# Products that nobody reads in five idle stretches of TensorE, in a two-layer gated cross-attention block with routed experts

**Profiler page.** One profiled execution on the slowest core, in us unless ns is written; L12 is line 12 of the kernel. 1 busy time (PEld: TensorE's weight loads), 2 busy tenths in 40 slices (PEclk: granted clock), 3 DMA queues, 4 the chain that ended last, 5 costly groups with the idle time before them and its releaser, 6 DMA issues. The chain is left out here.

```text
span 752.8 us, 15996 instructions
## 1 busy us (share of the span) xinstructions
PE 595.1 (79%) x5555; PEld 531.4 (71%) x5555; DVE 550.4 (73%) x1173; ACT 351.3 (47%) x873; POOL 250.6 (33%) x253
## 2 busy tenths in 40 slices
PE   4559999799524888888885699998681899999950
PEld 3239999699522777777784599997581689999940
DVE  5958898568996699999974478887558675545437
ACT  2256776523125444444432565655255455565620
POOL 2436777700200000000001266666200475555520
PEclk9999999989955899999997899999755899999985
DMA  8020000030000000000000000000195122222229
GB/s 230 2 64 1 3 2 3 2 116 0 1 0 0 1 1 0 0 0 0 0 0 1 1 2 2 2 3 2 40 374 202 50 84 79 78 77 77 68 75 303
DMA packets 27631, 36.66 MB, mean 49 GB/s; under 512 B 4024, under 2 KB 22265, under 8 KB 27438
## 3 DMA queue, kind: packets, MB, share of 16 engines
q1 hardware_dynamic: 23822, 25.56, 10.5%
q0 software_dynamic: 3744, 10.23, 4.3%
HBM read 26.47 MB, written 9.31 MB: 48 GB/s over the span
## 5 line engine op out<-in xcount | busy, mean ns | idle before, releaser
L948 POOL TENSOR_TENSOR rstd<-mv,eps_col 128x16 f32<-128x16 f32 (+2 forms) x6 | 1.3, 210 | 277.6 <-DVE mv L472 277.6
L978 POOL TENSOR_TENSOR p_lo<-prob,p_hi 128x616 f16<-128x616 f32 x64 | 87.2, 1362 | 5.1
L972 POOL CAST p_hi<-prob 128x616 f16<-128x616 f32 x64 | 44.6, 697 | 68.5 <-ACT prob L1101 68.5
L1029 POOL DMA_INDIRECT y_rows<-rn,dst_row x39 | 43.2, 1108 | 54.4 <-DVE rn L897 53.1
L1101 ACT ACTIVATE prob<-prob 128x616 f32<-128x616 f32 x64 | 46.0, 718 | 32.4 <-DVE prob L575 32.3
L1109 ACT ACTIVATE pT<-ps 128x512 f32<-128x512 f32 (+1 forms) x96 | 46.8, 522 | 26.9 <-PE ps L1440 26.5
L575 DVE TENSOR_TENSOR prob<-ps,smax 128x308 f32<-128x308 f32 x128 | 55.3, 474 | 2.2
L1025 POOL DMA_INDIRECT xin<-x_rows,src_row x39 | 38.3, 982 | 52.6 <-DVE dst_row L864 41.0
L461 DVE CAST ehT_hi<-ehid 128x512 fp32r<-128x512 f32 x39 | 16.6, 426 | 52.9 <-ACT ehid L1331 52.8
L570 DVE TENSOR_REDUCE smax<-ps 128x8 f32<-128x616 f32 x64 | 50.6, 790 | 0.2 <-PE ps L1356 0.2
L1354 PE MATMUL ps<-wgu_hi,fxT_hi 128*128 128x352 f32 x128 | 45.0, 352 | 7.1 <-ACT fxT_lo L1215 7.1
(11 more groups left out here) (282 smaller groups left out, 2037.8 us busy)
## 6 DMA issues: line engine op xcount, KB each, us to landing
el_w<-in_L_ffn_W_dram SPq DMA_DIRECT2D x16, 512.0 KB, 9.9
eh_w<-y_rows SPq DMA_DIRECT2D x16, 256.0 KB, 6.0
x_sb<-in_x_dram SPq DMA_DIRECT2D x4, 512.0 KB, 8.5
x_rows<-rn SPq DMA_DIRECT2D x4, 512.0 KB, 9.8
out_dram<-x_sb SPq DMA_DIRECT2D x16, 128.0 KB, 3.5
stage<-in_L_xattn_W_dram SPq DMA_DIRECT2D x2, 512.0 KB, 3.9
eb<-in_L_ffn_b_dram SPq DMA_DIRECT2D x1, 1024.0 KB, 10.3
w<-in_L_ffn_w_down_dram SPq DMA_DIRECT2D x1, 704.0 KB, 7.5
```

Of the source, the lines that this page charges most:

```text
L972: pool.tensor_copy(p_hi[:, t % 2, c], prob[:, t % 2, c]).then_inc(s["hi"], 1)
L978: pool.tensor_tensor(p_lo[:, t % 2, c], prob[:, t % 2, c], p_hi[:, t % 2, c], ALU.subtract).then_inc(s["lo"], 1)
L1029: pool.indirect_dma_start(y_rows, bass.IndirectOffsetOnAxis(ap=dst_row[:, j:j + 1], axis=0), ey[:, j % YRING], None) .then_inc(y_out[j % Y ...
```

**Starting point.**

| | us |
|---|---|
| three runs | 751.41, 754.19, 754.39 (median 754.19) |
| profiled execution | 754.52, of which the span is 752.8 |
| TensorE busy | 595.1 (79% of the span) |
| VectorE busy | 550.4 (73%) |
| ScalarE busy | 351.3 (47%) |
| GpSimd busy | 250.6 (33%) |
| mean granted clock of TensorE | 0.903 |

**Task.**

```python
x = x + tanh(g_xattn[0]) * L0_xattn(layernorm(x), ctx)   # 16 heads of 16, then relu(out @ W1 + b1) @ W2 + b2
x = x + tanh(g_ffn[0])   * L0_ffn(layernorm(x))          # 256 -> 704 gated SiLU, inputs and weights rounded to 4 bits
x = x + tanh(g_xattn[1]) * L1_xattn(layernorm(x), ctx)   # the same attention, with Wo behind it
x = x + tanh(g_ffn[1])   * L1_ffn(layernorm(x))          # 8 experts 256 -> 512 -> 256, the best 2 for each token
```

**Patch.** A helper `keep_warm(bank, count)` issues `count` products of `ones_b` with `ones_b` read four times over, 512 columns each, into a bank of `ps` that the next real product there starts anew. It is called at five places: 6 between adding to `bar` and waiting for it at barrier 2; 10 behind barrier 4 ahead of tile 0's transposes of the FFN, and 4 ahead of tile 1's; 10 between adding and waiting at barrier 6; 10 ahead of the first gathered tile's transposes, with 1 more behind these. At the two barriers the two lines of `barrier` are written out, with the fillers between them.

```diff
@@ -1493,8 +1493,15 @@
                 for k in range(-3, TILES + 2):
                     step(k)
 
+            def keep_warm(bank, count):
+                for _ in range(count):
+                    pe.matmul(ps[:, bank].rearrange("p (a n) -> p a n", a=4), ones_b[:, :], bcast(ones_b[:, :], 1, 4), start=True, stop=True)
+
             attention(0)
-            barrier(pe, 2)
+            pe.drain().then_inc(bar, 1)
+            pe.wait_ge(rt["const"], 1)
+            keep_warm(0, 6)
+            pe.wait_ge(bar, 10)
 
             def up(c, par):
                 wait(pe, ml["relu"], 2 * (c - 1))
@@ -1635,6 +1642,7 @@
                     f_xlow(t + 2, par)
 
             for t in range(2):
+                keep_warm(6, 4 if t else 10)
                 f_transpose(t)
                 f_xlow(t, t)
             f_gate_up(0, 0, 0)
@@ -1652,7 +1660,9 @@
             barrier(pe, 5)
 
             attention(1)
-            barrier(pe, 6)
+            pe.drain().then_inc(bar, 1)
+            keep_warm(0, 10)
+            pe.wait_ge(bar, 30)
 
             def r_transpose(t):
                 k = t % RB
@@ -1738,7 +1748,9 @@
             def expert_of(j):
                 return pe.value_load(meta[0:1, j:j + 1], min_val=0, max_val=EXPERTS - 1)
 
+            keep_warm(4, 10)
             x_transpose(0)
+            keep_warm(4, 1)
             expert = [expert_of(0)]
             x_transpose(1)
             for j in range(SLOTS + 2):
```

**Estimate beforehand.** The prediction took TensorE's half clock at the head of each dense stage as the bound. Gains of 0.6 + 1.2 + 2.3 + 0.5 = 4.6 us gave a forecast of 749.6 us, its own range 747.5 to 751.7, overall 745.8 to 753.3.

**After the run.** Run time went down by 0.68%.

The changed kernel takes 748.19 us (median of 9 runs, 746.62 to 750.40) against 753.90 us for the kernel before in the same session (9 runs, 751.41 to 755.82): a ratio of 0.9932, 95% interval 0.9912 to 0.9952. It is faster by 5.1 us (3.6 to 6.6, the ratio times 753.9). The forecast was 749.6 us, with 747.5 to 751.7 as its own range; 748.2 lies in it.

The account below looks back on a forecast made before the run.

Parts of the forecast that it names:

- What bounds the kernel: Every dense stage opens with TensorE at half clock, and there TensorE is what the next engine waits for.
- MLP, forecast 0.6: Six fillers ahead of the MLP gain 0.6 us of a 2.6 us prize; bounds -1.6 to +2.2.
- FFN, forecast 1.2: Ten and four fillers at the FFN's head gain 1.2 us, if the level outlives two transposes and one product.
- upper bound of 2.8: Most the FFN could gain: 2.3 us from products at full speed, up to 0.5 from faster transposes.
- Routing, forecast 2.3: Ten fillers ahead of the routing gain 2.3 us, with the clock up for 2 us; bounds -0.65 to +3.3.
- lateness of 0.65: At the routing, fillers at half clock make the TensorE chain slip by 0.65 us.
- The cap of 3.3: At most 3.3 us at the routing, as the logits' copy stands behind the third expert's weights on VectorE.
- Experts, forecast 0.5: 10 + 1 fillers ahead of the experts' first six products gain 0.5 us; bounds -0.3 to +1.5.
- The first: Rival: the level rises during the fillers and is gone when dense work comes; 2.1 us gained, 752.1; chance 0.16.
- The second: Rival: the clock is up before each stage and kept; 8.3 us gained, 745.9; chance 0.10.
- The third: Rival: transposes don't hold the level, so full speed ends soon after the routing's fillers; 2.6 us gained, 751.6; chance 0.08.
- The fourth: Rival: fillers don't move the clock at all and only cost time; 2.5 us slower, 756.7; chance 0.06.

Follow-up runs that it names:

- thin: The change with all fillers cut from 512 to 8 columns each, same count and places; 752.28 us, 0.9997 of the kernel before.
- after: The changed kernel itself, with the fillers at all five places, against the kernel before; 748.19 us, ratio 0.9932.
- only_ffn: The change with only the 10 and 4 fillers at the head of the FFN kept; 752.56 us, 0.9993 of the kernel before.
- bridge: The change with 8 instead of 4 and 2 more fillers at the FFN, 14, 3 and 1 at the experts; 745.29 us, 0.9885 of the kernel before.
- route_hold: The change plus one 512-column filler behind each of the routing's 16 transposed tiles; 746.65 us, 0.9910 of the kernel before.
- only_exp: The change with only the 10 + 1 fillers ahead of the experts kept; 751.21 us, 0.9974 of the kernel before.
- both: The change with the edits of bridge and route_hold together; 745.44 us, 0.9912 of the kernel before.
- route_tr: Fillers at the routing only, 17 transposes of the 32-bit identity in place of the ten products; 749.12 us in a single run.
- only_route: The change with only the ten fillers ahead of the routing kept; 749.19 us, 0.9938 of the kernel before.
- hold_two: route_hold with two experts' weights instead of three ahead of the logits' copy; 748.35 us, 0.9932 of the kernel before.
- more: both plus fillers at the end of the FFN and in attention's first two steps in layer 1; 742.07 us, 0.9854 of the kernel before.

**Why the prediction was right, step by step.**

**What bounds the kernel.** Right: every stage where the level was raised into the dense work became shorter, and thin, with the same queue and no level, gave nothing.

**MLP, forecast 0.6.** Mis-sized: 1.36 us in the mean, 2.3 in the pair. The step that failed is "the level is already 0.50 at 149.5, so the fillers would run at half". They begin right behind the transposes, while the level is still up, and run at full speed; the timeline of after, beside the earlier trace rows:

```profile
148.95 1.47 PE L1498 MATMUL ps<-ones_b 128*128 128x512 bf16 x6
150.07 0.47 PE L1354 MATMUL ps<-aT_hi,w_hi 128*128 128x256 f32 x1
```

The first product came 0.25 us late, not 1.6, and the half-speed products that followed in the earlier trace rows never came. And the prize is not 2.6 us each time: in the profile of only_ffn, without these fillers, the stretch was at 1.00 by itself.

**FFN, forecast 1.2.** Mis-sized: half of it or less, 0.64 for the head and 0.38 with the rounding ahead of it. The question was put rightly (whether the level outlives two transposes and one product) and the answer taken was too kind: it was lost in that gap in after and only_ffn, and was only back at 246.9 us in after. Timeline of after, beside the earlier trace rows:

```profile
240.79 1.04 PE L1498 MATMUL ps<-ones_b 128*128 128x512 bf16 x4
243.10 0.44 PE L1541 MATMUL ps<-ident,fn 128*128 128x128 f32 x2 [1.28 <-DVE fn L684]
...
244.40 0.50 PE L1354 MATMUL ps<-wgu_hi,fxT_hi 128*128 128x352 f32 x1
...
249.67 0.89 DVE L732 TENSOR_TENSOR fh<-fth,ps 128x704 f32<-128x704 f32 x1 [2.97 <-PE ps L1356]
```

VectorE's wait ahead of its first product fell from 4.24 to 2.97 us only; 1.85 were left in the bridge. In the three kernels with the bridge's fillers the head is 2.36 us below the mean without fillers (1.9 with the rounding), near the upper bound of 2.8.

**Routing, forecast 2.3.** 2.92, but not by the sum that gave 2.3: that took 2 us at full speed and left out the lateness of 0.65 which it had worked out itself. In after, a tile at full speed is 0.62 us, not the 0.55 put together from parts, and the level lasted for eleven tiles' transposes, to 547.2. From the first tile to the eleventh the transposes took 5.83 us (540.17 to 546.00) in place of 11.07 (541.33 to 552.40), 5.2 less; the eleventh before:

```profile
552.40 0.67 PE L1663 MATMUL ps<-ident,rn 128*128 128x128 f32 x2
```

The first pair came as late as worked out: it starts 1.93 us after the first normalising step (540.17 - 538.24) where it was 0.56 before (541.33 less 540.77, which is 20.56 ahead of the copy), 1.4 later. And the twelfth tile came 2.15 us behind the eleventh (548.15) where a tile took 1.17 before, since TensorE waited for ScalarE: 1.0 lost. So 5.2 - 1.4 - 1.0 = 2.8, the pair's 2.9 but for rounding; that this lies so near 2.3 is in part luck. The cap of 3.3 was too low: route_hold took 3.9 from the mean without fillers. It was read from the estimated landing of the third expert's load; with a faster chain ScalarE's third conversion begins 12.5 us after the first normalised tile instead of 16.1, and the conversions are the cap.

**Experts, forecast 0.5.** 0.58 in the mean, but as an average of outcomes 2.4 us apart, with the six products at 0.23 us in only_exp and at 0.43 in after. The timeline of after, beside the earlier trace rows:

```profile
579.36 0.44 PE L1714 MATMUL ps<-ident,xin 128*128 128x128 f32 x2 [1.11 <-DMA xin<-x_rows,src_row]
...
581.49 0.63 PE L1355 MATMUL ps<-el_w,xeT_hi 128*128 x1
581.91 0.63 PE L1356 MATMUL ps<-eh_w,xeT_lo 128*128 x1
```

**The rivals.** The first (up, then gone) is what happened at the FFN and, in after, among the experts; it failed at the MLP and in the routing. The second needed four good falls; the kernel `both`, with more fillers, has all four. The third fell in the routing: transposes with 8-column products held the level for 6 us, and in one run transposes alone raised it. The fourth fell with the first stretch of after; its clock is that of thin, where it cost nothing, since the 8-column fillers fit the gaps.

So the total came out (4.6 forecast, 5.1 measured, 5.5 by stages) partly by luck, by offset: MLP and routing gave 1.4 more than forecast, the FFN 0.6 to 0.8 less.

**What to carry to other kernels.**

Fill a wait of TensorE ahead of a stage whose start waits for TensorE, and carry the fillers up to the first dense product: in this kernel a gap of 2 to 3 us with a few transposes gave back some 70% of the prize at two places (0.64 + 0.58 kept of 2.36 + 1.73), and closing it was worth some 2.7 us, about as much as the routing's fillers. At the MLP they started right behind the last work, while the level was still up, and it never fell in seven profiles. Make them fit the wait. Where the level depends on the moment, judge a stage by several profiles: one pair showed 2.3 us at the MLP where 1.4 is the mean.

**What the runs showed of the hardware.**

- The granted clock came back from 0.50 to 1.00 while TensorE ran nothing but transposes of 32-bit data, 17 of them one behind the other (route_tr, one run; without fillers it stayed at 0.50 in only_exp), and pairs of transposes with 8-column products kept it there for 6 us. The same mix, entered at half, stayed at half for 20 us (thin: TensorE 19.39 of 20.40 us busy): which level a stage has depends on how it was entered.
- In the four profiles where the routing entered at full speed without fillers in its loop, the level was lost during, or within 0.8 us of, TensorE's wait of 0.7 to 1.5 us behind ScalarE's first weight conversion (after 547.2, only_route 548.3, route_tr 546.4, bridge 547.5 us). A filler per tile kept it (route_hold, hold_two, both, more). That the wait is the cause was not tested by itself.
- The level at one place differs between executions of the same instructions: the MLP without fillers took 46.13 to 48.76 us in six profiles, in one of them (only_ffn) at full speed throughout. The kernel before took 751.1 to 756.7 us in its runs; how much of that is the clock was not separated.
